# One loop for the feed-forward stage and the first routing pass

## The chip, the cores and the metric

One core of a Trainium2 chip. The metric is the device time of one execution in microseconds; 3226.64 is the median of three runs of the kernel before (3224.76 to 3228.54).

## What is computed

Two layers over 4096 tokens of 256 numbers (two sequences of 2048). What matters here is the middle of the first layer, from the output y of its gated recurrence to the choice of experts:

```python
x = _layernorm(x + y @ Wo, ln1_scale, ln1_bias)      # x normalised before
h = gelu(x @ W1 + b1)                                # 256 -> 1024
x = x_in + _layernorm(x + h @ W2 + b2, ln2_scale, ln2_bias)
xn = normalised rows of x
gate_logits = xn @ gate_kernel                       # 64 experts
weights, selected = top_k(gate_logits, 2)            # softmax over the two
```

Each token then goes through its two experts. The kernel sorts the tokens by expert: each (token, choice) pair gets a place in its expert's list, which is the number of earlier pairs with that expert. Layer two follows (a state space scan, and 16 experts with one choice).

## The kernel before

Tokens are taken in 8 blocks of 512 (`NB`, `BT`), each of four tiles of 128 rows (`TPB`). The stages follow each other: `gate_loop`, `gate_ffn`, `route` for the first layer, `expert_tiles`, `state_space`, `route` and `expert_tiles` for the second. Each stage is a block with one program for each of the five engines, written out by hand; an engine does its own instructions strictly in the written order, and waits on semaphores for others. At the end of a block all engines meet.

`gate_ffn` (L455) is a hardware loop over blocks (`Fori`). TensorE: `wo` (L558) multiplies by Wo into `pO`; `ffn` is the first matmul (L574), in eight parts into two buffers `pH`, which ScalarE empties with GELU (L605), and the second (L580), into `pW`; `turn` (L566) transposes x1 into `pT`. VectorE: `first` adds the residual to `pO` (L655), takes the statistics (`norm_stats`, L71, with the small steps L62 to L84) and normalises (L659); `z` (L644, L647) makes the input of the next `wo`; `second` does the same as `first` with `pW`. GpSimd: `x1` is three operations with scale and bias (L524, L525, L527), `out` three more (L534, L535, L537). Each engine's turn of the loop, for block i: TensorE wo(i), ffn(i-1), turn(i); VectorE first(i), z(i+1), second(i-1); GpSimd x1(i), out(i-1); ScalarE gelu(i-1), copy_xt(i).

`route` (L714) is unrolled. VectorE takes the statistics of the first four tiles, normalises them, takes those of the other 28, and then for each block: `choose(b)` finds the two largest logits and their indices (L927, L931), their difference (L934), the indices as float (L939) and the one-hot rows (L942, L950); `normalise(b + 2)` (L918); `place(b)` reads the rank of each pair (L969), copies the count (L971) and makes the slots (L972). TensorE: `turn` (L831), logits (L841), ranks (L858, L860, L862), which are products of the one-hot rows with a triangle and with ones, plus the counts so far. GpSimd writes each block's entries into the lists in DRAM with eight indirect transfers (L809); at the end, when all have landed, it gathers the lists (L814). VectorE and TensorE turn them into `token` and `place`, with which the experts' first gather (L1087) starts. SP stores the normalised rows (L779).

Of the kernel before, what the change touches and what calls it, by code (L numbers as in the profile page):

```python
# [17 lines left out]
BF16 = mybir.dt.bfloat16  # L18
I32 = mybir.dt.int32
# [435 lines left out]
def gate_ffn(nc, g, X, YS, SG, SUMS, ident):  # L455


    F = 4 * D
    FC = F // P
    with ExitStack() as stack:  # L460
        m_ = Memory(nc, stack, "gf")
        WO, W1, W2 = m_.sb("wo", [P, KD, D]), m_.sb("w1", [P, KD, F]), m_.sb("w2", [P, FC, D])
        gns, gnb, b1 = m_.sb("gns", [P, KD]), m_.sb("gnb", [P, KD]), m_.sb("b1", [P, FC])
        rows = {n: m_.sb(n, [P, D]) for n in ("ln1s", "ln1b", "b2", "ln2s", "ln2b")}
        group = m_.sb("group", [P, P])
        ST, MEAN = m_.sb("st", [P, BATCH, KD, 4]), m_.sb("mean", [P, BATCH, KD, 4])
        VAR, SQ, RS, TMP = (m_.sb(n, [P, BATCH, KD]) for n in ("var", "sq", "rs", "tmp"))
        AB = m_.sb("ab", [P, NB, KD, 2])
        Z = m_.sb("z", [P, KD, BT])
        XB = m_.sb("xb", [P, TPB, D])  # L470
        R, R2, X1N, X1, O2N = (m_.sb(n, [P, TPB, D]) for n in ("r", "r2", "x1n", "x1", "o2n"))
        XT, H = m_.sb("xt", [P, KD, BT]), m_.sb("h", [P, FC, BT])
        stats, mv = m_.sb("stats", [P, TPB, 6]), m_.sb("mv", [P, TPB, 2])
        rstd, tmp = m_.sb("rstd", [P, TPB]), m_.sb("tmp2", [P, TPB])
        pO, pW, pT = (m_.ps(n, [P, TPB, D]) for n in ("pO", "pW", "pT"))
        pH = [m_.ps(f"pH{n}", [P, BT]) for n in range(2)]
        pTf = pT[:].rearrange("p (c a) d -> p c (a d)", c=KD)
        s = {n: m_.sem(n) for n in ("gn_loaded", "wo_loaded", "loaded", "group_done", "st_done", "mean_done", "steps", "z_steps", "z_done", "wo_done",
                                    "residual_done", "x_loaded", "x1n_done", "x1_done", "xt_raw", "xt_done", "h_ready", "h_free", "w2_done",
                                    "r2_done", "o2n_done", "out_done", "pool_steps", "act_steps")}  # L480
        row = lambda n: rows[n][:].unsqueeze(1).to_broadcast([P, TPB, D])
        blk = lambda buf, i: buf[:, bass.ds(i * TPB, TPB), :]

        with nc.Block() as block:

            @block.sync
            def _(sp):

                for dst, name, done in ((gns, "gn_scale", "gn_loaded"), (gnb, "gn_bias", "gn_loaded"), (b1, "b1", "loaded")):
                    sp.dma_start(dst[:], g[name].rearrange("(k p) -> p k", p=P), allow_slow_non_contiguous=True)\  # L490
                        .then_inc(s[done], 16)
                for dst, name, done in ((WO, "Wo", "wo_loaded"), (W1, "W1", "loaded"), (W2, "W2", "loaded")):
                    sp.dma_start(dst[:], g[name].rearrange("(k p) n -> p k n", p=P)).then_inc(s[done], 16)
                for name in rows:
                    sp.dma_start(rows[name][:], g[name].partition_broadcast(P)).then_inc(s["loaded"], 16)
                x_blocks = g["x"].rearrange("(b t p) d -> b p t d", p=P, t=TPB)
                sp.dma_start(XB[:], x_blocks[0]).then_inc(s["x_loaded"], 16)
                with sp.Fori(1, NB) as i:
                    sp.wait_ge(s["out_done"], i + 1)
# [1306 lines left out]
```

## Time and profile before

| | |
|---|---|
| median of three runs | 3226.64 us |
| the profiled execution | 3244.09 us, span 3242.3 us |
| granted TensorE clock, mean | 0.897 of full speed |
| TensorE, matmuls busy | 2644.0 us (82%) |
| VectorE busy | 1915.0 us (59%) |
| ScalarE busy | 1100.5 us (34%) |
| GpSimd busy | 1381.8 us (43%) |

The profile is of one execution. PE is TensorE (PEld its weight loads), DVE VectorE, ACT ScalarE, POOL GpSimd, SP the engine that issues most transfers. L580 is line 580 of the kernel. Times are in microseconds from the start of the span. In a row of the timeline, like instructions that follow each other are merged (x4): start, time from the start of the first to the end of the last, engine, line, operation, what it writes and reads. In brackets stands how long the engine was idle ahead of it, and what released it. A granted clock of 1.00 is 2.4 GHz, of 0.50 it is 1.2 GHz.

### The profile page before, as it was taken

Reading aid. Unit: us, or ns where it says so; the run is one execution under the profiler, and the core shown is the slowest. Engines: PE = TensorE matmul, PEld = TensorE weight load, DVE = VectorE, ACT = ScalarE, POOL = GpSimd, SP = SyncE. Lnnn points to the kernel's source line nnn. Section 1 sums busy time; section 2 is a strip of 40 time slices with the busy share of each in tenths; the row PEclk is TensorE's granted clock in tenths of the full one; section 3 lists DMA queues with packets and bytes.
Section 4 is the critical chain, followed back from the end, with each engine's and each line's share of the span. In section 5 each row is a group of like instructions: output and inputs, shape, how many; then the busy total and the mean of one; then the engine's idle time right before and its main releaser. Section 6 shows DMA issues by size and latency. Waiting matters only on the chain. (4 is left out here: it accounts for less than half of the span.)

```text
span 3242.3 us, 36222 instructions
## 1 busy us (share of the span) xinstructions
PE 2644.0 (82%) x12202; PEld 1809.4 (56%) x12202; DVE 1915.0 (59%) x3395; ACT 1100.5 (34%) x1766; POOL 1381.8 (43%) x865
## 2 busy tenths in 40 slices
PE   6772599754999999997488888988878776997998
PEld 3331366543999999996133333433433334666997
DVE  6999687362221221222789999999899994331211
ACT  6775122100111111111445545556465430221111
POOL 0000244335333333332059688697786851112332
PEclk9886799955999999998689998989989887998999
DMA  3000100012899999886200010110000101116996
GB/s 112 0 1 0 44 13 19 13 41 70 322 325 321 327 325 324 320 310 215 96 26 33 26 40 27 38 35 27 33 33 33 33 26 33 40 39 220 350 346 240
DMA packets 95181, 395.13 MB, mean 122 GB/s; under 512 B 21366, under 2 KB 48518, under 8 KB 72544
## 3 DMA queue, kind: packets, MB, share of 16 engines
q1 hardware_dynamic: 73472, 351.46, 30.9%
q0 software_dynamic: 21600, 42.37, 3.6%
q8 instruction: 49, 0.80, 0.1%
q14 instruction: 60, 0.49, 0.1%
HBM read 364.94 MB, written 39.29 MB: 125 GB/s over the span
## 5 line engine op out<-in xcount | busy, mean ns | idle before, releaser
L1327 POOL TENSOR_TENSOR ss_h<-ss_h,ss_cs 128x2048 f32<-128x2048 f32 x128 | 579.1, 4526 | 78.3 <-DVE ss_h L1693 70.3
L1407 PE MATMUL ss_y<-ss_h,all_ident 128*128 128x512 f32 x1024 | 525.8, 662 | 52.2 <-POOL ss_h L1327 52.0
L1176 DVE TENSOR_TENSOR experts_in<-experts_sil,experts_pU 128x512 f32<-128x512 f32 x176 | 120.9, 687 | 646.6 <-PE experts_pU L1120 612.8
L1693 DVE TENSOR_TENSOR_SCAN ss_h<-ss_da,ss_c_h,ss_dbu 128x512 f32<-128x512 f32 x384 | 470.7, 1268 | 7.4 <-ACT ss_da L1553 0.6
L1407 PEld LDWEIGHTS ss_y<-ss_h,all_ident 128*128 128x128 f32 x1024 | 215.3, 214 | 329.2 <-issue 263.1
L1553 ACT ACTIVATE ss_da<-ss_dt,ss_decay 128x512 f32<-128x512 f32 x512 | 326.7, 711 | 119.1 <-DVE ss_h L1693 69.0
L1686 DVE TENSOR_TENSOR ss_dbu<-ss_dtx,ss_bB 128x1024 f32<-128x1024 f32 x256 | 314.5, 1228 | 62.5 <-PE ss_bB L1397 36.0
L1120 PE MATMUL experts_pG<-experts_xt,experts_wa 128*128 128x128 f32 x2816 | 346.8, 277 | 0.9 <-DMA experts_wa<-in_w_all 0.9
L1120 PE MATMUL experts_pU<-experts_xt,experts_wa 128*128 128x128 f32 x2816 | 344.4, 276 | 0.0
L1129 PE MATMUL experts_pY<-experts_wa,experts_in 128*128 128x256 f32 x1408 | 332.7, 379 | 0.0
L1120 PEld LDWEIGHTS experts_pG<-experts_xt,experts_wa 128*128 128x128 f32 x2816 | 331.8, 193 | 1.3 <-ACT experts_xt L1146 1.1
L1120 PEld LDWEIGHTS experts_pU<-experts_xt,experts_wa 128*128 128x128 f32 x2816 | 330.0, 193 | 0.0
L1093 POOL DMA_INDIRECT moe_ys<-experts_y,moe_place x128 | 130.6, 1020 | 427.7 <-DVE experts_y L1169 422.2
L1146 ACT ACTIVATE experts_xt<-experts_pT 128x256 f32<-128x256 f32 x176 | 67.6, 384 | 605.6 <-PE experts_pT L1110 605.6
L1129 PEld LDWEIGHTS experts_pY<-experts_wa,experts_in 128*128 128x128 f32 x1408 | 254.2, 190 | 27.3
L218 PE MATMUL gl_bank<-gl_xt,gl_w 128*128 128x512 f32 x384 | 187.3, 649 | 70.0 <-ACT gl_xt L244 58.6
L809 POOL DMA_INDIRECT moe_lists<-route_entry,route_sl x96 | 93.0, 969 | 271.8 <-DVE route_sl L972 246.3
L1087 POOL DMA_INDIRECT experts_xr<-moe_rows,moe_token x176 | 170.3, 968 | 69.3 <-issue 54.6
L1155 ACT ACTIVATE experts_sil<-experts_pG 128x512 f32<-128x512 f32 x176 | 105.1, 597 | 256.9 <-PE experts_pG L1120 138.1
L218 PEld LDWEIGHTS gl_bank<-gl_xt,gl_w 128*128 128x128 f32 x384 | 78.5, 208 | 173.4 <-issue 97.8
L1397 PE MATMUL ss_bB<-ss_bc,ss_sel 128*128 128x512 bf16 x128 | 50.5, 395 | 142.1 <-DVE ss_dbu L1686 142.1
L1693 DVE TENSOR_TENSOR_SCAN ss_h<-ss_da,ss_dbu 128x512 f32<-128x512 f32 x128 | 149.2, 1207 | 2.8 <-ACT ss_da L1553 0.6
(318 smaller groups left out, 3675.5 us busy)
## 6 DMA issues: line engine op xcount, KB each, us to landing
experts_wa<-in_w_all SPq DMA_DIRECT2D x176, 1536.0 KB
ss_cs<-ss_c_rows SPq DMA_DIRECT2D x64, 512.0 KB, 3.6
moe_rows<-route_xn SPq DMA_DIRECT2D x16, 512.0 KB
ss_h<-moe_ys SPq DMA_DIRECT2D x5, 1024.0 KB, 8.4
all_x<-in_x SPq DMA_DIRECT2D x8, 512.0 KB, 9.1
gf_xb<-in_x SPq DMA_DIRECT2D x8, 512.0 KB, 3.9
moe_rows<-all_x SPq DMA_DIRECT2D x8, 512.0 KB, 3.0
experts_xr<-moe_rows,moe_token POOLq DMA_INDIRECT x176
```

Source lines behind the costliest of these rows:

```text
L218: mm = pe.matmul(bank[n % RING][:], W[:, k, f * D + c * P:f * D + (c + 1) * P], XT[:, k], start=(k == 0), stop=(k == KD - 1))
L1087: pool.indirect_dma_start(XR[t % TURN][:], None, r.rows, bass.IndirectOffsetOnAxis(ap=r.token[:, t:t + 1], axis=0))\
L1093: pool.indirect_dma_start(r.ys, to, Y[t % BUF][:], None, bounds_check=T * r.K - 1, oob_is_err=False)\
L1120: mm = pe.matmul(out[t.two][:, f * P:(f + 1) * P], w[t.w][:, k, f * P:(f + 1) * P], XT[t.two][:, k], start=(k == 0), stop=(k == KD - 1))
L1129: mm = pe.matmul(pY[t.two][:, 0:D], IN[t.two][:, f], WD[t.w][:, f], start=(f == 0), stop=(f == FS - 1))
L1155: nc.scalar.activation(SIL[t.two][:].rearrange("p f t -> p (f t)"), pG[t.two][:], ACT.Silu)\
L1176: nc.vector.tensor_tensor(IN[t.two][:].rearrange("p f t -> p (f t)"), SIL[t.two][:], pU[t.two][:], ALU.mult)\
L1327: pool.tensor_tensor(h[:], h[:], CS[q % 2][:, n % GROUP].unsqueeze(1).to_broadcast([P, CI, BT]), ALU.mult)\
L1407: mm = pe.matmul(y[:, c], ident[:], H[(b * N + n) % RING][:, c], start=(n == 0), stop=(n == N - 1))
L1553: ins = A_(DA[k % AHEAD][:, c], DT[b % 2][:, c], ACT.Exp, scale=DECAY[:, c, n:n + 1])
L1686: V.tensor_tensor(DBU[:], DTX[b % 2][:, part], bB[:].unsqueeze(1).to_broadcast([P, 2, BT]), ALU.mult)\
L1693: ins = V.tensor_tensor_scan(H[(b * N + n) % RING][:, c], DA[(b * N + n) % AHEAD][:, c], DBU[:, c % 2], first, ALU.mult, ALU.add)
```

## The change

`gate_ffn` and the first `route` become one stage, `gate_ffn_route`, whose steps are written out (no hardware loop). Step i, for i from 0 to 10, does the feed-forward's work as before, and in the same programs routing's: transposes and logits of block i-2, the choice, ranks, places and list transfers of block i-3. The row statistics are taken block by block in `route_rows`. Logits and ranks have no PSUM of their own: they lie in the two halves of `pW`, and the routing transposes in `pT`, with waits that keep the users apart. The second routing pass keeps `route`. The middle of the diff:

```diff
--- before
+++ after
-def gate_ffn(nc, g, X, YS, SG, SUMS, ident):
...
+def gate_ffn_route(nc, g, X, YS, SG, SUMS, gate, r, ident):
...
+        pO, pW, pT = (m_.ps(n, [P, TPB, D]) for n in ("pO", "pW", "pT"))
+        pH = [m_.ps(f"pH{n}", [P, BT]) for n in range(2)]
+        pTf = pT[:].rearrange("p (c a) d -> p c (a d)", c=KD)
+        pL, pR = (pW[:, 2 * n:2 * n + 2].rearrange("p t d -> p (t d)") for n in range(2))
+        pLt = pL[:, 0:TPB * E].rearrange("p (t e) -> p t e", e=E)
+        pRt = pR[:, 0:(TPB + 1) * E].rearrange("p (t e) -> p t e", e=E)
...
+        STEPS = range(NB + 3)
+        inside = lambda b: 0 <= b < NB
...
+                sp.dma_start(XB[:], x_blocks[0]).then_inc(s["x_loaded"], 16)
+                sp.dma_start(G[:], gate.rearrange("(k p) e -> p k e", p=P)).then_inc(s["gate_loaded"], 16)
+                routed = r.rows[0:T].rearrange("(b t p) w -> b p t w", p=P, t=TPB)
+                for i in range(1, NB + 1):
+                    if i < NB:
+                        wait(sp, "out_done", i)
+                        sp.dma_start(XB[:], x_blocks[i]).then_inc(s["x_loaded"], 16)
+                    wait(sp, "rxn_done", i * TPB)
+                    sp.dma_start(routed[i - 1, :, :, 0:D], RXN[(i - 1) % 2][:]).then_inc(rows_stored[(i - 1) % 2], 16)
...
+                wait(pool, "loaded", LOADED)
...
+                def x1(i):
+
+                    wait(pool, "xt_raw", i)
+                    wait(pool, "x1n_done", i * TPB + TPB)
+                    ch.link(pool.tensor_tensor(X1[:], X1N[:], row("ln1s"), ALU.mult))
+                    pool.tensor_tensor(X1[:], X1[:], row("ln1b"), ALU.add).then_inc(s["x1_done"], 1)
+                    wait(pool, "x1_done", i + 1)
+                    pool.tensor_tensor(blk(X, i), X1[:], row("b2"), ALU.add).then_inc(s["residual_done"], 1)
+                    wait(pool, "residual_done", i + 1)
+
+                def out(i):
+
+                    wait(pool, "o2n_done", i * TPB + TPB)
+                    ch.link(pool.tensor_tensor(O2N[:], O2N[:], row("ln2s"), ALU.mult))
+                    ch.link(pool.tensor_tensor(O2N[:], O2N[:], row("ln2b"), ALU.add))
+                    wait(pool, "x_loaded", i * 16 + 16)
+                    pool.tensor_tensor(blk(X, i), XB[:], O2N[:], ALU.add).then_inc(s["out_done"], 1)
+
+                def enlist(b):
+                    wait(pool, "slots_ready", b + 1)
+                    for j in range(TPB):
+                        for k in range(K):
+                            pool.indirect_dma_start(lists, bass.IndirectOffsetOnAxis(ap=SL[b % 2][:, j, k:k + 1], axis=0),
+                                                    entry[:, b * TPB + j, k], None).then_inc(listed[b % 2], 16)
+
+                for i in STEPS:
+                    if inside(i):
+                        x1(i)
+                    if inside(i - 3):
+                        enlist(i - 3)
+                    if inside(i - 1):
+                        out(i - 1)
...
+                def turn(i):
+
+                    wait(pe, "x1_done", i + 1)
+                    wait(pe, "rxt_done", (i - 1) * KD)
+                    for c in range(KD):
+                        for j in range(TPB):
+                            mm = pe.transpose(pTf[:, c, j * P:(j + 1) * P], X1[:, j, c * P:(c + 1) * P], ident[:])
+                    mm.then_inc(s["xt_raw"], 1)
+
+                def ffn_up(i):
+                    wait(pe, "xt_done", i * KD + KD)
+                    for f in range(FC):
+                        wait(pe, "h_free", i * FC + (f + 1) - 2)
+                        for k in range(KD):
+                            mm = pe.matmul(pH[f % 2][:], W1[:, k, f * P:(f + 1) * P], XT[:, k], start=(k == 0), stop=(k == KD - 1))
+                        mm.then_inc(s["h_ready"], 1)
+
+                def ffn_down(i):
+                    wait(pe, "h_free", i * FC + FC)
+                    wait(pe, "w2_read", i * TPB)
+                    wait(pe, "slots_ready", i - 1)
+                    for j in range(TPB):
+                        for f in range(FC):
+                            mm = pe.matmul(pW[:, j], H[:, f, j * P:(j + 1) * P], W2[:, f], start=(f == 0), stop=(f == FC - 1))
+                        mm.then_inc(s["w2_done"], 1)
+
+                def route_turn(b):
+                    wait(pe, "rxn_done", b * TPB + TPB)
+                    wait(pe, "rxt_done", b * KD)
+                    for c in range(KD):
+                        for j in range(TPB):
+                            mm = pe.transpose(pTf[:, c, j * P:(j + 1) * P], RXN[b % 2][:, j, c * P:(c + 1) * P], ident[:])
+                    mm.then_inc(s["rxt_raw"], 1)
+
+                def logits(b):
+                    wait(pe, "rxt_done", b * KD + KD)
+                    wait(pe, "index_done", b)
+                    wait(pe, "w2_read", min(b + 2, NB) * TPB)
+                    for j in range(TPB):
+                        for k in range(KD):
+                            mm = pe.matmul(pLt[:, j], RXT[:, k, j * P:(j + 1) * P], G[:, k], start=(k == 0), stop=(k == KD - 1))
+                    mm.then_inc(s["logits_done"], 1)
+
+                def ranks(b):
+                    wait(pe, "onehot_done", b * TPB + TPB)
+                    wait(pe, "slots_ready", b)
+                    wait(pe, "w2_read", min(b + 2, NB) * TPB)
+                    for j in range(TPB + 1):
+                        pe.matmul(pRt[:, j], ident[:], COUNT[:], start=True, stop=False)
+                        for q in range(j):
+                            mm = pe.matmul(pRt[:, j], ones[:], OH[:, q], start=False, stop=(j == TPB and q == TPB - 1))
+                        if j < TPB:
+                            mm = pe.matmul(pRt[:, j], tri[:], OH[:, j], start=False, stop=True)
+                    mm.then_inc(s["rank_done"], 1)
+
+                wait(pe, "wo_loaded", 16)
+                for i in STEPS:
+                    if inside(i):
+                        wo(i)
+                    if i == 1:
+                        wait(pe, "loaded", LOADED)
+                        wait(pe, "gate_loaded", 16)
+                        wait(pe, "consts", 1)
+                    if inside(i - 3):
+                        ranks(i - 3)
+                    if inside(i - 1):
+                        ffn_up(i - 1)
+                    if inside(i - 2):
+                        route_turn(i - 2)
+                    if inside(i - 1):
+                        ffn_down(i - 1)
+                    if inside(i):
+                        turn(i)
+                    if inside(i - 2):
+                        logits(i - 2)
...
+                def copy_route(b):
+                    wait(act, "rxt_raw", b + 1)
+                    wait(act, "logits_done", b)
+                    for c in range(KD):
+                        A_(RXT[:, c], pTf[:, c], ACT.Copy).then_inc(s["rxt_done"], 1)
+
+                for i in STEPS:
+                    if inside(i - 1):
+                        gelu(i - 1)
+                    if inside(i - 2):
+                        copy_route(i - 2)
+                    if inside(i):
+                        copy_xt(i)
+                wait(act, "dif_done", NB)
+                A_(EX[:], DIF[:], ACT.Exp).then_inc(s["exp_done"], 1)
...
+                def first(i):
+                    wait(dve, "x1_done", i)
+                    for j in range(TPB):
+                        if j % 2 == 0:
+                            wait(dve, "wo_done", i * TPB + (j + 2))
+                        last = ch.mark(V.tensor_tensor(R[:, j], pO[:, j], X[:, i * TPB + j], ALU.add))
+                    ch.wait(last)
+                    normalise(lambda j: R[:, j], X1N, "x1n_done", 1e-6)
+
+                def second(i):
+                    wait(dve, "out_done", i)
+                    wait(dve, "residual_done", i + 1)
+                    for j in range(TPB):
+                        if j % 2 == 0:
+                            wait(dve, "w2_done", i * TPB + (j + 2))
+                        V.tensor_tensor(R2[:, j], pW[:, j], X[:, i * TPB + j], ALU.add).then_inc(s["w2_read"], 1)
+                    wait(dve, "w2_read", i * TPB + TPB)
+                    normalise(lambda j: R2[:, j], O2N, "o2n_done", 1e-6)
+
+                def route_rows(b):
+                    wait(dve, "out_done", b + 1)
+                    wait(dve, "rxt_raw", b - 1)
+                    if b > 1:
+                        dve.wait_ge(rows_stored[b % 2], 16 * (b // 2))
+                    normalise(lambda j: X[:, b * TPB + j], RXN[b % 2], "rxn_done", 1e-5)
+
+                def choose(b):
+                    a, e = b * TPB, (b + 1) * TPB
+                    wait(dve, "logits_done", b + 1)
+                    for j in range(TPB):
+                        mx = V.max(V8[:, j], pLt[:, j])
+                    mx.then_inc(s["max_done"], 1)
+                    wait(dve, "max_done", b + 1)
+                    for j in range(TPB):
+                        mx = V.max_index(I8[:, j], V8[:, j], pLt[:, j])
+                    mx.then_inc(s["index_done"], 1)
+                    V.tensor_tensor(DIF[:, a:e], V8[:, :, 1], V8[:, :, 0], ALU.subtract).then_inc(s["dif_done"], 1)
+                    wait(dve, "dif_done", b + 1)
+                    wait(dve, "index_done", b + 1)
+                    ch.link(V.tensor_copy(IDX[:], I8[:, :, 0:K]))
+                    for j in range(TPB):
+                        last = ch.mark(V.tensor_scalar(OH0[:, j], iota[:], IDX[:, j, 0:1], None, ALU.is_equal))
+                    ch.wait(last)
+                    for j in range(TPB):
+                        V.scalar_tensor_tensor(OH[:, j], iota[:], IDX[:, j, 1:2], OH0[:, j], ALU.is_equal, ALU.add)\
+                            .then_inc(s["onehot_done"], 1)
+
+                def place(b):
+                    wait(dve, "rank_done", b + 1)
+                    if b > 1:
+                        dve.wait_ge(listed[b % 2], LISTED * (b // 2))
+                    for j in range(TPB):
+                        for k in range(K):
+                            ch.mark(V.scalar_tensor_tensor(JUNK[:, j * K + k], iota[:], IDX[:, j, k:k + 1], pRt[:, j],
+                                                           ALU.is_equal, ALU.mult, accum_out=RK[:, j, k:k + 1]))
+                    ch.link(V.tensor_copy(COUNT[:], pRt[:, TPB]))
+                    V.scalar_tensor_tensor(SL[b % 2][:], IDX[:], float(T), RK[:], ALU.mult, ALU.add).then_inc(s["slots_ready"], 1)
+                    wait(dve, "slots_ready", b + 1)
+
+                z(0)
+                for i in STEPS:
+                    if inside(i - 3):
+                        choose(i - 3)
+                    if inside(i):
+                        first(i)
+                    if inside(i - 3):
+                        place(i - 3)
+                    if inside(i - 2):
+                        route_rows(i - 2)
+                    if inside(i + 1):
+                        z(i + 1)
+                    if inside(i - 1):
+                        second(i - 1)
+
...
             gate_loop(nc, g["x"], g["w_proj"], X, YS, SG, SUMS, ident, (r0, r1))
-            gate_ffn(nc, g, X, YS, SG, SUMS, ident)
-        route(nc, "route0", X, g["router0"], r0, ident)
+            gate_ffn_route(nc, g, X, YS, SG, SUMS, g["router0"], r0, ident)
         expert_tiles(nc, "experts0", r0, g["w_all0"], ident)
         state_space(nc, g, X, r0, ident)
```

The bodies of `wo`, `ffn_up`, `ffn_down`, `z`, `choose`, `place` and the end of the stage (from the counts to `place`) are those of before.

## Rows read from the trace of the kernel before

**Rows 1.** Windows: the loop's steady turns, and from the last second matmul to the experts.
```profile
core 0: us, PE busy (x) PEld busy (x) DVE busy (x) ACT busy (x) POOL busy (x), PEclk, DMA share, GB/s
405.35:603.32 197.97, 192.84 (x722) 132.15 (x721) 146.84 (x404) 47.20 (x66) 87.74 (x36) 1.00 0.05 16
634.40:795.57 161.17, 70.42 (x388) 65.65 (x388) 81.33 (x498) 10.19 (x18) 71.71 (x80) 0.51 0.09 28
```

**Rows 2.** Timeline of TensorE, one turn of the feed-forward.
```profile
391.44 14.07 PE L580 MATMUL gf_pW<-gf_w,gf_h 128*128 128x256 f32 x64 [0.86 <-ACT gf_h L605]
405.35 1.04 PE L566 MATMUL gf_pT<-all_ident,gf_x 128*128 128x128 f32 x8
406.23 3.62 PE L558 MATMUL gf_pO<-gf_wo,gf_z 128*128 128x256 f32 x16
409.68 13.90 PE L574 MATMUL gf_pH<-gf_xt,gf_w 128*128 128x512 f32 x32
```

**Rows 3.** Timeline of VectorE in the feed-forward, and the durations of line 84 (minimum/median/maximum, ns).
```profile
405.66 0.75 DVE L655 TENSOR_TENSOR gf_r<-gf_pW,all_x 128x256 f32<-128x256 f32 x2 [6.15 <-PE gf_pW L580]
...
412.60 1.41 DVE L655 TENSOR_TENSOR gf_r<-gf_pO,all_x 128x256 f32<-128x256 f32 x4
...
415.89 1.68 DVE L84 TENSOR_SCALAR gf_mv<-gf_mv 128x4 f32<-128x4 f32 x1
...
418.01 2.19 DVE L65 TENSOR_TENSOR gf_tmp<-gf_rstd 128x4 f32<-128x4 f32 x1
...
422.42 1.38 DVE L659 TENSOR_SCALAR gf_x1n<-gf_r,gf_mv,gf_rstd 128x256 f32<-128x256 f32 x4
...
634.42 0.75 DVE L655 TENSOR_TENSOR gf_r<-gf_pW,all_x 128x256 f32<-128x256 f32 x2 [6.05 <-PE gf_pW L580]
...
L84 DVE TENSOR_SCALAR gf_mv<-gf_mv x16: 169/170/1694, 358.4 to 637.1; 128x4 f32<-128x4 f32 x16
```

**Rows 4.** Timeline of GpSimd in the feed-forward: `x1`, then `out`.
```profile
384.11 2.60 POOL L524 TENSOR_TENSOR gf_x<-gf_x1n,gf_ln1s 128x1024 f32<-128x1024 f32 x1 [13.47 <-DVE gf_x1n L659]
...
389.67 2.35 POOL L527 TENSOR_TENSOR all_x<-gf_x,gf_b 128x1024 f32 x1 [0.19 <-POOL gf_x L525]
412.76 2.35 POOL L534 TENSOR_TENSOR gf_o2n<-gf_o2n,gf_ln2s 128x1024 f32<-128x1024 f32 x1 [20.75 <-DVE gf_o2n L659]
415.19 2.35 POOL L535 TENSOR_TENSOR gf_o2n<-gf_o2n,gf_ln2b 128x1024 f32<-128x1024 f32 x1
417.81 2.37 POOL L537 TENSOR_TENSOR all_x<-gf_xb,gf_o2n 128x1024 f32 x1 [0.27 <-POOL gf_o2n L535]
```

**Rows 5.** Timeline of VectorE in the first routing pass.
```profile
652.36 1.40 DVE L76 BATCH_NORM_STATS2 route_stats<-all_x 128x6 f32<-128x256 f32 x4
...
657.22 1.38 DVE L918 TENSOR_SCALAR route_xn<-all_x,route_mv,route_rstd 128x256 f32<-128x256 f32 x4
...
674.36 0.62 DVE L927 MAX8 route_v<-route_pL 128x8 f32<-128x64 f32 x4
...
677.00 0.87 DVE L950 SCALAR_TENSOR_TENSOR route_oh<-route_iota,route_idx,route_oh 128x64 bf16<-128x64 f32 x4
...
681.33 0.28 DVE L969 SCALAR_TENSOR_TENSOR route_junk<-route_iota,route_idx,route_pR 128x64 f32<-128x64 f32 x1 [2.15 <-PE route_pR L860]
...
683.20 0.17 DVE L972 SCALAR_TENSOR_TENSOR route_sl<-route_idx,route_rk 128x8 int32<-128x8 f32 x1
```

**Rows 6.** Timeline of TensorE: logits in the first and second routing pass.
```profile
661.86 3.67 PE L841 MATMUL route_pL<-route_gate,route_xt 128*128 128x64 f32 x16 [1.17 <-ACT route_xt L885]
...
2805.28 1.85 PE L841 MATMUL route_pL<-route_gate,route_xt 128*128 128x16 f32 x16
```

**Rows 7.** Timeline of GpSimd, end of the first routing pass.
```profile
783.58 0.96 POOL L809 DMA_INDIRECT moe_lists<-route_entry,route_sl  x1 [0.30 <-issue]
786.47 0.98 POOL L814 DMA_INDIRECT route_lst<-moe_lists,route_list_i  x1 [1.93 <-issue]
795.57 0.95 POOL L1087 DMA_INDIRECT experts_xr<-moe_rows,moe_token  x1 [8.13 <-POOLq L109]
```

**Rows 8.** Waits in the first routing pass: total, times, longest; "remote" names no releaser.
```profile
DVE route_v L927 <- remote: 11.8, 2, 6.6
```

380 lines of the change are left out of this document (179 added, 201 removed).

## The prediction

> **What bounds the kernel now.** I read the windows by stage first [rows 1], to see what each stage is short of. In the feed-forward's steady stretch TensorE is busy 192.8 of 198.0 us at full granted clock, VectorE 146.8, GpSimd 87.7: TensorE bounds it, with 33.0 us for each of six turns. From the last second matmul to the experts' first gather 161.2 us pass, with TensorE busy 70.4 at half its clock, VectorE 81.3, GpSimd 71.7. Nothing is full there; the engines wait for each other. That stretch is routing, and it is what the change would hide.
>
> Then TensorE in order of time [rows 2]: a turn is second matmul (14.1), transposes (1.0), Wo (3.6), first matmul (13.9) and some tenths for the last GELU and the copy. I call T(b) the moment at which block b's second matmul lets `second` make its last two adds: T(0) is 405.66, T(7) is 634.42 [rows 3]. Six turns of 33.0 put T(6) at 603.5, so the last turn, which has no Wo, takes 30.9.
>
> Then VectorE beside GpSimd [rows 3, 4]. `second` is over 7.0 after T (405.66 to 412.60, where `first` starts). `first` has the same steps and two adds more, so 7.7 alone, but lasts 11.2 here (412.60 to 423.80): its L84 lasts 1.68 against a median of 0.17, its L65 2.19, and both end as L535 and L537 of GpSimd end. Adds that read PSUM and BN statistics beside L534 keep their durations (four adds in 1.41). So VectorE work with all its data in SBUF stands still while GpSimd computes: 7.4 us for `out` (412.76 to 420.18), 7.9 for `x1` (384.11 to 392.02).
>
> **The change, part by part.** Routing of blocks i-2 and i-3 enters step i on every engine. I sum the work first, then the waits, which turn out to matter more.
>
> *Work per block.* VectorE: choosing 3.5 (674.36 to 677.87), placing 2.0 (681.33 to 683.37), statistics and normalising 6.2 (652.36 to 658.60) [rows 5]. TensorE: transposes 1.0 as for x1, or 2 at half clock; logits 1.85 warm, 3.7 at half clock [rows 6]; ranks 3.4 at half clock (677.87 to 681.33 in [rows 5]), so 1.7 warm. Without waits TensorE would need 33.0 + 4.6 = 37.6 a step.
>
> *The new order.* VectorE in step i: choose(i-3), first(i), place(i-3), route_rows(i-2), z(i+1), second(i-1). TensorE: wo(i), ranks(i-3), ffn_up(i-1), route_turn(i-2), ffn_down(i-1), turn(i), logits(i-2). Both are strictly in order. So the second matmul of i-1 stands behind route_turn(i-2); that needs route_rows(i-2), which stands behind placing, first and choosing, and these behind second(i-2), which waits for the second matmul before. That is a ring from T to T. `z` isn't in it, as only the next step's Wo needs it. What hid `first` and `second` was the freedom to run on while both matmuls ran; in the ring the second matmul can't start before they and routing's work are over.
>
> *Length of the ring, steps 3 to 7.*
> Second: 7.0.
> Choosing: 3.5 alone, but out(i-2) starts on GpSimd as it starts and takes 7.4. Its first 1.5 read PSUM and go on; L934, L939, L942 and L950 have all their data in SBUF. The trace has none of them beside GpSimd arithmetic, so what they lose lies between 0 and 5.9 (7.4 - 1.5). The nearest rows are L84 and L65, just as small and wholly stopped, so I take 5.6, with some tenths slipping in between GpSimd's three operations: 9.1.
> First: 7.7, as `out` is then over.
> Placing and rows: x1(i) runs beside them for 7.9. Placing (its reads are of PSUM up to the last operation) and 1.9 of statistics go on; some 4.1 of small operations and normalising are left when `x1` ends, less what slips in: 11.7 (bounds: 8.2 with no stop, 12.1 with all of 4.2 behind it).
> Transposes 1.0, second matmul 14.1.
> Sum 7.0 + 9.1 + 7.7 + 11.7 + 1.0 + 14.1 = **50.6**, against 33.0.
> TensorE's own way round: 7.0 + 9.1 until the ranks may start, 3.4 (it has stood idle for 9 us and runs at half clock), first matmul 14.4 with its start slow, 1.0, 14.1: 49.0. So its work is hidden, with 1.6 to spare. GpSimd: 7.9 + 10.1 for eight list transfers of 0.96 + 0.30 [rows 7] + 7.4 = 25.4, which fits.
>
> *Step 2* has no choosing and no placing: 7.0, first beside `out` 11.2 as now, rows beside `x1` 12.0, 1.0, 14.1 = 45.3 (+12.3). *Step 8* has no Wo, first, x1 or z, so rows come early and TensorE's way counts: 7.0 + 9.1 + ranks 1.8 + 13.9 + 1.0 + 14.1 = 46.9, against 30.9 (+16.0). Steps 0 and 1 stay. Loop: 12.3 + 5 x 17.6 + 16.0 = **+116.3**.
>
> *After T(7)*, now 161.2 to the experts' first gather at 795.57. New: 7.0 + 9.1; ranks(6) 3.4 (TensorE nearly idle, so half clock); placing 2.0; rows 6.2; transposes 2.0; copy 1.1; logits 3.7; choosing 3.5; ranks 3.4; placing 2.0; 0.6 of handovers: 44.0. Then as now [rows 7]: 0.3 to the first list transfer, seven intervals of 1.26 to the last, 2.9 to the gather of the lists, 9.1 to the experts: 21.1. Together 65.1, so **-96.1**. Constants, the block boundary, the statistics of 28 tiles and the list transfers of seven blocks lie in the 161.2 and leave the end with it.
>
> *At nothing:* GpSimd's constants (2 us) lie under the load of the weights, for which it waits anyway; the gate's load and eight row stores enter SP's queue between x loads that have a step of slack; ScalarE's copies for routing use idle time, and without it would cost 1.1 a step.
>
> *The unrolled instruction streams.* In the routing of before, which is unrolled already, L927 waits twice for 11.8 us together with no instruction named as releaser [rows 8]. If that is TensorE short of instructions, the unrolled loop may have it too. Bounds: 0 and +12. I take 0, as the steps have slack on TensorE, and the 11.8 leave with the old stage.
> The Trainium skill, "Runtime: NRT & Kernel Launch", section on instruction fetch mechanics, says that an engine streams its instructions by itself, mostly hidden, and that unrolling is the better form since a branch may force a fetch. By it the unrolled loop costs nothing or even gains; the looped turns at 33.0 with 0.9 of waits leave next to nothing to gain, so there the trace doesn't bear it out.
>
> **Sum.** +116.3 - 96.1 = +20.2. The profiled execution took 3244.09 (span 3242.3), 17.5 above the median of 3226.64; the difference, set on the median, gives **3246**, rounded down.
> The rule that speaks against this change is in the skill's "SBUF — State Buffer", in its list of practical consequences: an operation of VectorE with two SBUF inputs, or a copy, cast or `tensor_scalar` in a two-port mode, and a GpSimd operation exclude each other for a whole instruction. For choosing it gives the same 9.1; even if L939 and L942 ran in no such mode, L934 and L950 would be stopped.
>
> **Rivals.**
> *Faster: choosing isn't stopped.* If its small operations keep GpSimd out instead, it costs 3.5, `first` then 8.7 (stopped by the rest of `out`), the ring is 46.0 and TensorE's way 43.4. Five steps save 4.6 each, step 8 and the tail 5.6 each: 34, so **3212**. For it: L524 took 2.60 where L534 took 2.35 [rows 4], so GpSimd too waits at times. Against: L84 and L65. The change breaks even at 47.7 a full step (20.2 over seven places). If nothing were stopped, 41.6 a step, it would be **3181**; against that stands all of `first`'s 11.2.
> *No change: half of it.* Choosing loses 3.3 less: 47.3 a step, -23, **3223**.
> *Slower still: TensorE's stalls.* If the waits of [rows 8] come in the loop as well, +12; if they and the 17.5 between profile and median come from profiling, the old routing is really that much shorter: up to +17.5. In the middle **3261**.
> *The overlap fails* on the shared PSUM, since logits and ranks lie in `pW`: logits wait for four adds (0.8), under the transposes of x1 (1.0). I give it nothing.
>
> **How the numbers follow.** Forecast (3237 to 3256) 0.56, stalls 0.10, half 0.13, choosing not stopped 0.12, nothing stopped 0.09. What a measurement can tell from no change is 0.2%, 6.5 us. So faster 0.21, same 0.13, slower 0.66. The range 3208 to 3267 takes in all but the last case and the tips of others; the forecast's own is 3237 to 3256.
>
> **What would show it.** Right: in steps 3 to 7 second matmuls some 50 us apart; choosing's small operations stopped for 2 us twice; TensorE idle some 9 us ahead of the ranks and under 2 ahead of routing's transposes; experts starting 20 us later, the stages behind them as long as before. Wrong: steps under 47.7, ranks that start within 4 us of the end of `second`, a half clock through the first matmul, or a later stage of another length.

## The result, and the profile after

The changed kernel takes **3263.38 us** (median of 4, 3262.80 to 3266.01), the kernel before, timed beside it, 3227.36 (4 runs): ratio 1.011, with an interval of 1.0098 to 1.0123. It is 36 us slower, where +20 was forecast. The profiled execution took 3262.80 (span 3261.0, mean granted clock 0.898).

The same windows as in [rows 1], for the kernel after: the end of step 1 and steps 2 and 3 up to T(2), three steady steps, the last two, and from T(7) to the experts' first gather.

```profile
core 0: us, PE busy (x) PEld busy (x) DVE busy (x) ACT busy (x) POOL busy (x), PEclk, DMA share, GB/s
405.35:500.90 95.55, 75.19 (x295) 52.94 (x294) 65.28 (x232) 15.35 (x24) 36.15 (x20) 0.87 0.07 23
500.94:648.83 147.89, 118.91 (x506) 84.78 (x505) 105.78 (x408) 23.01 (x36) 65.71 (x42) 0.88 0.07 22
648.83:747.04 98.21, 76.33 (x320) 53.64 (x318) 56.49 (x232) 15.34 (x24) 36.51 (x25) 0.84 0.08 22
747.04:812.55 65.51, 15.60 (x92) 13.69 (x92) 31.20 (x157) 2.60 (x4) 23.36 (x21) 0.52 0.04 11
```

In the feed-forward TensorE was busy 97% of the time at full clock; now 80% (118.91 of 147.89) at 0.88. VectorE has 72%, GpSimd 44%. No engine is full, so the step is set by a chain of waits. The stretch behind T(7) is down to 65.5 us.

One of the steady steps, from T(2) = 500.94 to T(3) = 550.23. The timeline of TensorE (start, duration, idle time ahead and its releaser in brackets), which answers to [rows 2]:

```profile
501.85 1.97 PE L687 MATMUL gf_pW<-gf_gate,gf_rxt 128*128 128x64 f32 x16
503.65 3.67 PE L644 MATMUL gf_pO<-gf_wo,gf_z 128*128 128x256 f32 x16
516.41 0.69 PE L695 MATMUL gf_pW<-gf_count,all_ident 128*128 128x64 f32 x2 [9.08 <-DVE gf_oh L846]
...
519.58 14.84 PE L661 MATMUL gf_pH<-gf_xt,gf_w 128*128 128x512 f32 x32
535.28 1.09 PE L678 MATMUL gf_pT<-all_ident,gf_rxn 128*128 128x128 f32 x8 [0.86 <-DVE gf_rxn L800]
536.21 13.98 PE L670 MATMUL gf_pW<-gf_w,gf_h 128*128 128x256 f32 x64
```

VectorE in the same step, which answers to [rows 3, 5]; L817 is `second`'s adds, L807 `first`'s, L800 normalises for either and for routing:

```profile
500.94 0.76 DVE L817 TENSOR_TENSOR gf_r<-gf_pW,all_x 128x256 f32<-128x256 f32 x2 [6.05 <-PE gf_pW L670]
...
507.89 0.62 DVE L832 MAX8 gf_v<-gf_pW 128x8 f32<-128x64 f32 x4
...
509.36 1.06 DVE L838 TENSOR_TENSOR gf_dif<-gf_v 128x4 f32<-128x4 f32 x1
510.45 0.17 DVE L841 CAST gf_idx<-gf_i 128x8 f32<-128x8 uint32 x1
510.66 4.79 DVE L843 TENSOR_SCALAR gf_oh<-gf_iota,gf_idx 128x64 bf16<-128x64 f32 x4
515.48 0.87 DVE L846 SCALAR_TENSOR_TENSOR gf_oh<-gf_iota,gf_idx,gf_oh 128x64 bf16<-128x64 f32 x4
516.27 1.41 DVE L807 TENSOR_TENSOR gf_r<-gf_pO,all_x 128x256 f32<-128x256 f32 x4
...
522.57 1.38 DVE L800 TENSOR_SCALAR gf_x1n<-gf_r,gf_mv,gf_rstd 128x256 f32<-128x256 f32 x4
...
525.74 0.74 DVE L858 SCALAR_TENSOR_TENSOR gf_sl<-gf_idx,gf_rk 128x8 int32<-128x8 f32 x1
```

And GpSimd, which answers to [rows 4] (`out`, then `x1`):

```profile
508.06 2.33 POOL L608 TENSOR_TENSOR gf_o2n<-gf_o2n,gf_ln2s 128x1024 f32<-128x1024 f32 x1 [15.62 <-DVE gf_o2n L800]
510.47 2.35 POOL L609 TENSOR_TENSOR gf_o2n<-gf_o2n,gf_ln2b 128x1024 f32<-128x1024 f32 x1
512.89 2.34 POOL L611 TENSOR_TENSOR all_x<-gf_xb,gf_o2n 128x1024 f32<-128x1024 f32 x1
524.10 2.35 POOL L599 TENSOR_TENSOR gf_x<-gf_x1n,gf_ln1s 128x1024 f32<-128x1024 f32 x1 [8.87 <-DVE gf_x1n L800]
```

Read the three together. `second` runs 7.0 us (500.94 to 507.9), choosing 8.4 (to 516.27). `out` starts at 508.06, and the operations of choosing that have all data in SBUF stand still beside it: L838 until L608 ends, L843 until L611 ends at 515.23 (4.79 for four of about 0.25 each, which take 0.74 together when GpSimd does no arithmetic, as the run with `out` behind choosing shows below). The one cast slips in between two of GpSimd's operations. TensorE, whose ranks need the one-hot rows, idles 9.08. `first` is then free (7.6), placing and the rows of routing take 11.3 beside `x1` (523.87 to 535.2), routing's transposes start 0.1 later, and the second matmul behind them: 7.0 + 8.4 + 7.6 + 11.3 + 1.0 + 14.0 = 49.3. That is the ring of the forecast.

In each step the four adds of L817 come in two pairs, and the start of the later pair marks T. These starts give the table; the kernels of the experiments stand in it as well, and are referred to below. "Tail" is T(7) to the experts' first gather, the span is the whole kernel.

| kernel | step 2 | steps 3 to 7 | step 8 | T(0) to T(7) | tail | span |
|---|---|---|---|---|---|---|
| before, first profile | 33.0 | 32.9 to 33.0 | 30.9 | 228.8 | 161.2 | 3242.3 |
| before, profiled again | 33.0 | 32.9 to 33.0 | 30.9 | 228.8 | 143.7 | 3225.8 |
| after | 46.6 | 49.3 to 49.6 | 48.6 | 342.0 | 65.5 | 3261.0 |
| loops unrolled only | 32.9 | 32.9 | 30.9 | 228.4 | 143.7 | 3225.1 |
| `out` of one operation | 43.1 | 45.2 to 45.7 | 44.6 | 314.7 | 61.8 | 3227.6 |
| `out` behind choosing | 46.5 | 47.9 to 50.8 | 44.3 | 337.9 | 62.8 | 3253.0 |
| ranks later | 46.7 | 51.2 to 51.6 | 44.0 | 347.6 | 65.5 | 3269.1 |
| rows earlier | 37.3 | 48.3 to 50.0 | 48.8 | 331.9 | 59.8 | 3252.1 |
| ranks later, rows earlier | 37.3 | 47.4 to 47.8 | 38.6 | 314.1 | 59.8 | 3226.5 |
| reordered | 37.3 | 38.0 to 38.9 | 39.0 | 269.6 | 60.1 | 3185.6 |
| reordered, `enlist` first | 37.3 | 38.0 to 44.2 | 39.6 | 290.3 | 59.8 | 3207.8 |

### The profile page after: what moved, and what is told of

Same layout as the page of the kernel before. It is cut to its first block and busy times, and to the rows that moved or that the text cites. A ratio compares the mean times of both kernels' runs of the same rounds, so it can differ in the third digit from the quotient of the medians.

```text
span 3261.0 us, 35676 instructions
## 1 busy us (share of the span) xinstructions
PE 2642.3 (81%) x12202; PEld 1800.3 (55%) x12202; DVE 1939.8 (59%) x3491; ACT 1092.3 (33%) x1760; POOL 1377.5 (42%) x865
## 5 line engine op out<-in xcount | busy, mean ns | idle before, releaser
L1594 PE MATMUL ss_y<-ss_h,all_ident 128*128 128x512 f32 x1024 | 527.5, 664 | 50.8 <-POOL ss_h L1514 50.7
L1584 PE MATMUL ss_bB<-ss_bc,ss_sel 128*128 128x512 bf16 x128 | 50.6, 395 | 141.4 <-DVE ss_dbu L1873 141.4
```

Of the source, the lines that this page charges most:

```text
L1594: mm = pe.matmul(y[:, c], ident[:], H[(b * N + n) % RING][:, c], start=(n == 0), stop=(n == N - 1))
```

## The experiments

The theory was the ring: the change moves routing's VectorE work into the path from one second matmul to the next, and loses there what it saves behind T(7). The rivals were instruction streams (unrolling itself costs time), TensorE's order as the true bound, and an old routing that is shorter than its first profile showed.

**The kernel before, unchanged.** The loop cost what was forecast, and yet the kernel came out 16 us slower than the sum. The large term that did not come from the loop was the 161.2 us behind T(7).

> The kernel before, unchanged, timed and profiled again. Theory: the waits without a releaser in its first routing pass (about 16 us in the first profile, where eight blocks took from 10.5 to 18 us each) belong to that one execution, since that execution took 3244.1 against a median of 3227. Then this profile shows a time near 3227, the experts' first gather near 779 instead of 795.6, and blocks of 10.5 to 12 us. Rival: the waits are the kernel's own, the gather stays at 795 to 796, and the missing 16 us between the forecast and the result must be looked for in the new kernel or in later stages.

Measured: 3226.75 (10 runs, 3223.22 to 3233.25), ratio to the other runs of the same kernel 0.9995 (0.9984 to 1.0005). Its profiled execution took 3227.53, close to the median, unlike the first one's 3244.09. The windows of [rows 1], again:

```profile
core 0: us, PE busy (x) PEld busy (x) DVE busy (x) ACT busy (x) POOL busy (x), PEclk, DMA share, GB/s
405.77:603.75 197.98, 192.85 (x722) 132.21 (x721) 146.78 (x404) 47.19 (x66) 87.67 (x36) 1.00 0.06 16
634.85:778.50 143.65, 70.21 (x388) 65.60 (x388) 81.62 (x498) 10.20 (x18) 71.80 (x80) 0.51 0.10 32
```

The turns are the same to 0.01 us, with the same busy times; the stretch behind T(7) holds the same work, and is 17.5 us shorter. The waits of the first profile in that stretch (total, times, longest):

```profile
ACT route_xt L885 <- remote: 41.3, 2, 21.8
DVE route_junk L969 <- remote: 14.6, 3, 5.5
```

Like the L927 of [rows 8] they name no releaser, and the second profile has no such wait in this stretch. Not all of the 41.3 is excess: in the second profile the same copy (L885) waits for TensorE eight times, mostly 9.4 to 9.6 each. What is excess shows where a result has long been ready and nobody takes it up. Here TensorE's logits are complete at 695.25, and VectorE takes them up at 701.44; in the second profile it does so 0.1 behind them (695.66 and 695.77). First profile, then second:

```profile
691.60 3.65 PE L841 MATMUL route_pL<-route_gate,route_xt 128*128 128x64 f32 x16
701.44 0.62 DVE L927 MAX8 route_v<-route_pL 128x8 f32<-128x64 f32 x4 [6.58 <-remote]
```
```profile
692.01 3.65 PE L841 MATMUL route_pL<-route_gate,route_xt 128*128 128x64 f32 x16
695.77 0.63 DVE L927 MAX8 route_v<-route_pL 128x8 f32<-128x64 f32 x4 [1.49 <-PE route_pL L841]
```

So at this wait it wasn't TensorE that was late, as the prediction had considered for such waits. TensorE's waits for the one-hot rows are shorter there too, in the first profile and then in the second:

```profile
PE route_pR L858 <- DVE route_oh L950: 32.0, 8, 9.4
```
```profile
PE route_pR L858 <- DVE route_oh L950: 17.1, 8, 3.7
```

What held the engines in that one execution isn't known. It doesn't belong to every run of the kernel: 25 others lie between 3223.6 and 3234.9.

**The loops unrolled, and nothing else.**

```diff
-                with dve.Fori(1, NB - 1) as i:
+                for i in range(1, NB - 1):
```

(the same on SP, GpSimd, TensorE and ScalarE, in the kernel before)

> The kernel before with the feed-forward's hardware loops written out, and nothing else. Theory: written-out code costs nothing, 3227 within 3 us, turns of 33.0 us. Rival (the other 16 us of the change lie in unrolling): 3235 to 3245, with turns over 33.5 or waits of TensorE that nothing releases.

Measured 3226.12 (10 runs), ratio 0.9991 (0.9981 to 1.0001); turns of 32.9 us against 33.0. The unrolled stream costs nothing. This rules the instruction streams out as a cause.

**GpSimd's `out` of one operation.** It takes away two thirds of what stops choosing. It leaves out the scale and the bias of the last layer norm in `out`, so its result is not the kernel's; it serves to time the stop.

```diff
-                    ch.link(pool.tensor_tensor(O2N[:], O2N[:], row("ln2s"), ALU.mult))
-                    ch.link(pool.tensor_tensor(O2N[:], O2N[:], row("ln2b"), ALU.add))
```

> The changed kernel with out as one GpSimd operation instead of three: the last layer norm's scale and bias are left out there, so GpSimd holds the port for 2.4 us after second instead of 7.2. Theory (VectorE's small operations of choosing are stopped by GpSimd): choosing falls from 8.4 to about 4.3 us, steps 3 to 7 from 49.3 to about 45.2, step 2 by 3.5, step 8 and the tail by 4.1 each: 32 us less than the changed kernel, 3231. Rival (the steps are long through order and semaphores alone, and GpSimd's work is beside the point): under 6 us less, 3257 to 3263.

Measured 3229.54 (10 runs), ratio 1.0000 (0.9991 to 1.0010): 34 us less than after, and no slower than before. The full steps took 45.2 to 45.7 us. TensorE's idle time ahead of the ranks fell from 9.08 to 5.03:

```profile
505.13 0.69 PE L693 MATMUL gf_pW<-gf_count,all_ident 128*128 128x64 f32 x2 [5.03 <-DVE gf_oh L844]
...
508.30 15.50 PE L659 MATMUL gf_pH<-gf_xt,gf_w 128*128 128x512 f32 x32
523.99 1.09 PE L676 MATMUL gf_pT<-all_ident,gf_rxn 128*128 128x128 f32 x8 [0.20 <-DVE gf_rxn L798]
```

4.05 us off the stop, 3.9 off the step: choosing lies on the ring with its full length. The 0.20 at the end says that TensorE's own way is now nearly as long as VectorE's, so little more can be had here alone.

**`out` waits until choosing is over.** The same stop, removed by order and not by leaving work out.

```diff
+                    wait(pool, "onehot_done", i * TPB)
                     ch.link(pool.tensor_tensor(O2N[:], O2N[:], row("ln2s"), ALU.mult))
```

> The changed kernel, where GpSimd's out also waits until choosing is over (all work stays in). Theory (GpSimd's arithmetic stops VectorE's small operations wherever the two meet): choosing takes 3.5 us instead of 8.4, L843 0.8 instead of 4.8, and first, now beside out, 11 to 11.5 instead of 7.6, so the stop moves from one to the other. The ring gains 1, steps 3 to 7 are 48.3 to 48.8, and the time 3 to 8 us less than the changed kernel: 3255 to 3260. Rival (choosing is slow through its place in the order, after a long stretch of work, and not through GpSimd): choosing stays at 8 us, and the later out only adds: 3263 or more.

Measured 3255.43 (4 runs), ratio 1.0084 (1.0067 to 1.0100), 8 us less than after. VectorE, where all lines behind `out` are one higher:

```profile
510.33 0.74 DVE L844 TENSOR_SCALAR gf_oh<-gf_iota,gf_idx 128x64 bf16<-128x64 f32 x4
511.11 0.87 DVE L847 SCALAR_TENSOR_TENSOR gf_oh<-gf_iota,gf_idx,gf_oh 128x64 bf16<-128x64 f32 x4
...
515.20 1.73 DVE L84 TENSOR_SCALAR gf_mv<-gf_mv 128x4 f32<-128x4 f32 x1
```

Choosing takes 3.4 now, and `first` 11.2 in place of 7.6: the stop moved on to the next strictly ordered piece of the same ring. The 1.4 left over went to the clock. TensorE, done with the first matmul earlier, idled 4.47 ahead of the transposes, which then took 1.97 in place of 1.09, and the second matmul 14.55 in place of 13.98. So the middle full steps stay at 49.3 to 49.6, where 48.3 to 48.8 were expected, and the gain comes from step 8 (44.3 for 48.6) and the tail (62.8 for 65.5), which have no `first`.

**TensorE's ranks behind the first matmul.** If TensorE's order were the bound, this would free it of the 9 us idle.

```diff
-                    if inside(i - 3):
-                        ranks(i - 3)
                     if inside(i - 1):
                         ffn_up(i - 1)
+                    if inside(i - 3):
+                        ranks(i - 3)
```

> The changed kernel with ranks(i-3) behind ffn_up(i-1) on TensorE instead of ahead of it. TensorE no longer stands idle 9 us ahead of the ranks. Theory (in steps 3 to 7 VectorE's ring holds, TensorE's way is the shorter one): these steps stay at 49.3 within 0.5, only step 8 loses 3 to 5 us: 3258 to 3261. Rival (TensorE's idle time ahead of the ranks is what the steps cost): 5 or more less in each of six steps, 3235 or less.

Measured **3270.81** (4 runs), ratio 1.0122 (1.0105 to 1.0140): slower than after by 7 us, where 2 to 5 less were expected. The step as in the views above:

```profile
590.62 1.97 PE L678 MATMUL gf_pT<-all_ident,gf_rxn 128*128 128x128 f32 x8 [12.63 <-DVE gf_rxn L800]
592.38 15.18 PE L670 MATMUL gf_pW<-gf_w,gf_h 128*128 128x256 f32 x64
```

The idle time isn't gone, it stands elsewhere: 12.63 us, waiting for the rows, as the ring says. But now the transposes and the second matmul come right behind it, and both are on the ring. Windows over the end of the idle time and two stretches of the second matmul:

```profile
589.00:592.30 3.30, 1.68 (x8) 1.68 (x9) 3.19 (x9) 0.00 (x0) 2.38 (x4) 0.50 0.26 83
592.40:596.00 3.60, 3.60 (x13) 3.00 (x13) 0.52 (x1) 1.09 (x2) 2.68 (x4) 0.67 0.21 62
596.00:607.00 11.00, 11.00 (x53) 9.68 (x52) 0.76 (x2) 0.00 (x0) 0.90 (x1) 1.00 0.00 0
```

TensorE starts again at half clock (0.50, the lower of its levels, 1.2 GHz) and is back at 2.4 GHz within the matmul: 0.9 more for the transposes, 1.2 for the matmul, 2.1 a step. In the kernel after, the same half clock fell on the ranks and the start of the first matmul, which had slack. Step 8 gained 4.6 as expected. My expectation had priced the idle time itself, and not what stands behind it.

**VectorE's rows of routing ahead of `first`.** The ring loses `first` and placing.

```diff
+                    if inside(i - 2):
+                        route_rows(i - 2)
                     if inside(i):
                         first(i)
                     if inside(i - 3):
                         place(i - 3)
-                    if inside(i - 2):
-                        route_rows(i - 2)
```

> The changed kernel with VectorE's order choose, route_rows, first, place, z, second: the rows are ready before first. Theory: VectorE's ring is cut, but TensorE's way through the ranks (7.0 + 8.4 + 3.4 + 14.9 + 1.1 + 14.0 = 48.8) is nearly as long, so steps 3 to 7 fall only from 49.3 to about 48.8. Step 2 has no ranks and falls by 11 to some 36. Together some 13 to 16 us less than the changed kernel: 3248 to 3251. Rival (the ring through the rows is all that holds the steps): steps 3 to 7 fall to 42 or less, 3220 or less.

Measured 3252.25 (4 runs), ratio 1.0070 (1.0054 to 1.0087). Step 2 fell to 37.3, but the full ones stay at 48.3 to 50.0, now by TensorE's own way round:

```profile
508.40 0.69 PE L695 MATMUL gf_pW<-gf_count,all_ident 128*128 128x64 f32 x2 [9.08 <-DVE gf_oh L846]
...
511.57 16.45 PE L661 MATMUL gf_pH<-gf_xt,gf_w 128*128 128x512 f32 x32
527.85 1.04 PE L678 MATMUL gf_pT<-all_ident,gf_rxn 128*128 128x128 f32 x8
```

From T at 492.95: 15.4 to the ranks, 3.2 to the first matmul, 16.3 to the transposes (the granted clock is 0.50 in the first 4.4 of them), 0.9, and 14.1 for the second matmul: 49.9 of the 50.0 from T to T. So two rings of nearly the same length run through a step, and each hides the other.

**Both moves together,** the two diffs above in one kernel.

> Both moves: ranks behind ffn_up, rows ahead of first. Theory: both ways are cut, and what is left is that the second matmul writes over the ranks in pW and so waits for placing: 7.0 + 8.4 + 6.2 + 7.7 + 2.6 + 14.1 = 46.0 in steps 3 to 7, 36 in step 2, 39 in step 8: 37 us less than the changed kernel, about 3226. Rival (effects simply add): the sum of the two single moves, about 20 less, 3243.

Measured 3233.89 (10 runs), ratio 1.0022 (1.0012 to 1.0031): 29 us less than after, where 37 were expected, and still not faster than before. Full steps took 47.4 to 47.8, not 46.0:

```profile
570.51 15.80 PE L670 MATMUL gf_pW<-gf_w,gf_h 128*128 128x256 f32 x64 [9.10 <-DVE gf_sl L858]
```

With both rings cut, a third shows: the second matmul writes the PSUM tile in which the ranks lie, so it waits for placing (L858), which stands behind `first`. And it pays the half clock after 9.10 of idle time (granted 0.50 up to 574.0): 15.80 against the 14.1 expected, which is the 1.7 that was missing.

**Reordered on three engines.** Choosing, rows and placing first, then `z` and `first`; GpSimd's list transfers behind `out`; the ranks behind the first matmul. (The diff leaves out the same lines at their old places, and the move of the ranks, which stands above.)

```diff
                     if inside(i - 1):
                         out(i - 1)
+                    if inside(i - 3):
+                        enlist(i - 3)
...
                         choose(i - 3)
+                    if inside(i - 2):
+                        route_rows(i - 2)
+                    if inside(i - 3):
+                        place(i - 3)
+                    if i == 0:
+                        first(0)
                     if inside(i + 1):
+                        wait(dve, "wo_done", i * TPB + TPB)
                         z(i + 1)
+                    if 0 < i < NB:
+                        first(i)
```

> The routing stays in the loop, in another order. VectorE: choose, route_rows, place, z, first, second. TensorE: wo, ffn_up, ranks, route_turn, ffn_down, turn, logits. GpSimd: x1, out, enlist. Theory: the second matmul waits for choosing, rows and placing alone (7.0 + 8.4 + 6.2 + 2.0 = 23.6, or 25 with second stopped by x1), so steps of 39 to 41 us, step 2 at 36, step 8 at 38, and a tail 5 shorter: 65 to 72 us less than the changed kernel, 3191 to 3198, and 1% faster than the kernel before. Rival (the port waits only move: second now ends beside x1, and what choosing gains is lost there): steps of 45 or more, 3225 or more.

Measured **3187.98** (4 runs, 3187.47 to 3191.96), ratio **0.9883** (0.9867 to 0.9900): faster than before by 39 us and than after by 75. TensorE in a full step:

```profile
527.25 13.90 PE L661 MATMUL gf_pH<-gf_xt,gf_w 128*128 128x512 f32 x32
...
542.69 1.09 PE L678 MATMUL gf_pT<-all_ident,gf_rxn 128*128 128x128 f32 x8
544.95 14.05 PE L670 MATMUL gf_pW<-gf_w,gf_h 128*128 128x256 f32 x64 [1.17 <-DVE gf_sl L858]
559.87 1.09 PE L653 MATMUL gf_pT<-all_ident,gf_x 128*128 128x128 f32 x8 [0.88 <-POOL gf_x L600]
```

Nothing but two waits of about 1 us is left, and the clock is granted in full (1.00 from 520 to 559). A step takes 38.8 to 38.9 where TensorE's work alone was put at 37.6 in the forecast: TensorE bounds it again, but for those waits. The time is 3 us under the 3191 to 3198 expected. Choosing is stopped here as before (L843 takes 4.82), but TensorE has its first matmul to do meanwhile, so the stop can cost no more than those two waits. It is dear only in an order that puts it on the ring, as in the kernel after. The loop costs 40.9 us more than before (269.6 - 228.8, in unrounded times), the tail 83.5 less (143.65 - 60.14), the start 0.1 less and the stages behind 2.6 more. That is 40.2 less in all, as the spans have it (3225.8 and 3185.6); the medians differ by 39.

**The same with the list transfers ahead of `out`.** One part of the reordering undone.

```diff
                         x1(i)
-                    if inside(i - 1):
-                        out(i - 1)
                     if inside(i - 3):
                         enlist(i - 3)
+                    if inside(i - 1):
+                        out(i - 1)
```

> The reordered kernel with GpSimd's old order x1, enlist, out. Theory: the eight list transfers (10.1 us) stand ahead of out, which then ends 21 us after the second matmul instead of 15; rows wait for it: 20.9 + 6.2 + 2.0 + 14.1 = 43.3 in steps 3 to 7 instead of 38.8, and choosing, with no out beside it, takes 3.5. About 22 to 27 us more than the reordered kernel, 3210 to 3215. Rival (GpSimd's order is covered by slack): within 4 us of the reordered kernel, 3188 to 3192.

Measured 3207.88 (4 runs), ratio 0.9932 (0.9915 to 0.9949): 20 us of the 75 hang on this one exchange (22 to 27 were expected). VectorE:

```profile
545.71 1.41 DVE L76 BATCH_NORM_STATS2 gf_stats<-all_x 128x6 f32<-128x256 f32 x4 [8.86 <-POOL all_x L611]
```

Choosing runs free beside the transfers (L843 takes 0.93), but `out` stands behind eight of them and starts 12.6 us after T, not 7.8 as reordered, and the rows of routing are read from that block's `out`: they wait 8.86. In the kernel as changed the rows come so late in VectorE's order that this never shows.

## Why the forecast had the sign and missed 16 us

**The ring: right.** Forecast 50.6 us a full step, measured 49.3, by the same terms: second 7.0 (7.0), choosing 9.1 (8.4), first 7.7 (7.6), placing and rows 11.7 (11.3), transposes 1.0 (1.0), second matmul 14.1 (14.0). Choosing is the term taken from the far end of its bounds: of 5.6 expected, GpSimd took 4.9 (8.4 - 3.5). TensorE idle 9.08 ahead of the ranks and 0.86 ahead of the transposes are as foreseen. The Trainium skill, "SBUF — State Buffer", list of practical consequences, has VectorE operations with two SBUF inputs or in a two-port mode exclude GpSimd's for a whole instruction; the 4.79 of L843 beside `out`, against 0.74 where `out` waits until choosing is over, agrees.

**Steps 2 and 8: right within 2 us, by errors of both signs.** Step 2: 46.6 for 45.3. Its rows took 10.9 and not 12.0, but TensorE idled 11.0 ahead of them, which put the transposes (1.97) and the second matmul (15.75) at half clock; I had seen half clock at the ranks and missed it here. Step 8: 48.6 for 46.9, with ranks of 3.2 for 1.8 and a first matmul of 15.1 for 13.9, for the same reason.

**The loop and the new tail: right.** 342.0 - 228.8 = +113.3 (unrounded) for +116.3. The new tail is 65.5 for 65.1, in two parts with small errors of opposite sign: 43.5 to the last block's first list transfer (790.57) for 44.3, and 22.0 from there to the experts for 20.8.

**The old tail: wrong, and it is the miss.** The term "now 161.2" came from one execution, the same that lay 17.5 above the median. Profiled again it is 143.7, so the change saves 78.1 and not 96.1. That alone is 18.0 of miss; the loop, 3.0 shorter than forecast, takes some of it back. With +113.3, -78.1 and the start and the later stages (together +0.1), the spans differ by 35.2, and the medians by 36.0. I had noted that the profile was long by 17.5 and set only the difference on the median, which assumes that both kernels have the excess. The term that was mis-sized is the -96.1, and the reasoning that failed is "the 11.8 leave with the old stage": the second profile has no wait without a releaser in the old stage, and none of the 25 runs above comes within 9 us of that execution's 3244.09, so there was nothing to leave. The other half of that sentence, no such waits in the loop, was right. So the sign and the mechanism held, but 3263 lies outside the forecast's own 3237 to 3256. The rival that named this, with up to +17.5 and 3261 in the middle, came nearest and was given 0.10; its other branch, stalls of TensorE in the loop, didn't happen. The profile held reasons for more: an execution 17.5 above the median, and waits that no instruction explains in the very stage that the change takes away.

**The unrolled streams at nothing: right.** Unrolling alone measures 0.9991. The Trainium skill, "Runtime: NRT & Kernel Launch", section on instruction fetch mechanics, prefers the unrolled form; 32.9 against 33.0 a turn agrees, in the small.

**Rivals.** Choosing is stopped, so 3212 fell, and with it 3181, where nothing is stopped (the terms of its 41.6 a step add up to 41.5). "No change" fell. The overlap doesn't fail on the shared PSUM in this order, but the waits for placing (9.10 with both moves, 1.17 reordered) show that it is next in line; logits and ranks in PSUM of their own weren't tried.

## What to carry over

When work moves into a loop whose engines each run in strict order, trace the ring from a block's result through every queue back to the same point: the sum along it, and not the busy time of any engine, is the new step. Find out what the order does before judging the idea, as here the same overlap costs 36 us in one order and gains 39 in another. And if a profiled execution lies above the median by more than the effect sought, locate the excess first: a term taken from that stretch carries all of it.

## What was unexpected of the hardware

- An idle TensorE is dear by what stands behind it. After waits of 9.08 to 12.63 us, and also after the 4.47 with `out` behind choosing, the next work started at a granted clock of 0.50: the second matmul took 14.55 to 15.80 us against 14.0, the transposes 1.97 against 1.09. After the 1.17 in the reordered kernel it was 1.00. The half clock cost nothing where that work had slack, 1.4 to 2.1 a step where it had none.
- Small VectorE operations issued back to back (four of L843) didn't keep GpSimd's next operation out: L609 and L611 started 0.08 and 0.07 after the one before, and 4.79 us went by for work of 0.74.
- In one execution of the kernel before, one stage lasted 17.5 us longer than in a second one, with waits that name no releaser and that the second didn't have; in one of them a finished result lay 6.2 us before VectorE took it up. Its cause stays open.
